# Attention weights transposed in fp32, both fp16 halves made from the blocks in PSUM, and two row buffers in turn

## What was changed

The row buffer `e` and the memory of `pb` become a pair of fp32 row buffers that alternate by tile; the buffer of the other tile serves as `win`. The two fp16 halves are no longer made from the whole row. TensorE transposes fp32 blocks of the row, four to a PSUM bank, ScalarE makes the high half from the bank, TensorE subtracts that half in the bank by a matmul with a scaled negative identity, and ScalarE makes the low half from what is left. The loops over tiles take two tiles a turn. The DMA scratch is made smaller.

```diff
-        win = pb[:, :, :].rearrange("p s n -> p (s n)").bitcast(F32)
+        pair = (e, pb[:, :, :].rearrange("p s n -> p (s n)").bitcast(F32))
...
+        unit32 = sb("unit32", [P, P])
+        minus = sb("minus", [P, P], F16)
...
+        wt = [accs[1], acc_x]
...
# ScalarE
             def take_weights(s, i):
                 wait(act, attn_ready, s * T + i)
-                flat = pt[:, :, :, :].rearrange("p s t c -> p (s t c)")
-                for g in range(PG):
-                    w = min(8 * P, 2 * NP - g * 8 * P)
-                    take_group((group(s, i, g), g), flat[:, g * 8 * P:g * 8 * P + w], w)
+                def part(g, half, arrived, taken):
+                    w = blocks(g) * P
+                    act.wait_ge(arrived, weights_group(s, i, g) + 1)
+                    act.activation(pt[:, half, 4 * g:4 * g + blocks(g), :].rearrange("p t c -> p (t c)"),
+                                   wt[g % 2][:, 0:w], ACT.Copy, scale=SCALE_P).then_inc(taken, 1)
+
+                for g in range(0, WG, 2):
+                    part(g, 0, wt_ready, wt_hi)
+                    if g + 1 < WG:
+                        part(g + 1, 0, wt_ready, wt_hi)
+                    part(g, 1, wt_rest, wt_lo)
+                    if g + 1 < WG:
+                        part(g + 1, 1, wt_rest, wt_lo)
                 act.drain().then_inc(pt_made, 1)
...
-                    for b in range(2):
-                        cols = slice(b * CH, (b + 1) * CH)
-                        act.wait_ge(kept_ready, 2 * (s * T + i) + b + 1)
-                        act.activation(pb[:, 0, cols], e[:, cols], ACT.Copy, scale=SCALE_P).then_inc(ph_done, 1)
...
# VectorE
-                wait(v, pt_made, s * T + i)
+                wait(v, wt_ready, WG * (s * T + i))
                 v.scalar_tensor_tensor(win[:, 0:NP], e[:, :], mid, e[:, :], ALU.is_le, ALU.mult,
...
-            def weights_lo(s, i):
-                for b in range(2):
-                    cols = slice(b * CH, (b + 1) * CH)
-                    v.wait_ge(ph_done, 2 * (s * T + i) + b + 1)
-                    v.scalar_tensor_tensor(pb[:, 1, cols], e[:, cols], SCALE_P, pb[:, 0, cols],
-                                           ALU.mult, ALU.subtract).then_inc(pl_done, 1)
...
                     norm_factor()
-                    weights_lo(s, i)
...
# TensorE
-            def attention(s, i):
-                pe.wait_ge(ph_done, 2 * (s * T + i + 1))
-                pe.wait_ge(pl_done, 2 * (s * T + i + 1))
-                for g in range(PG):
-                    start_group(group(s, i, g), g)
-                    for j in range(8 * g, min(8 * g + 8, 2 * T)):
-                        last = pe.transpose(tp[g % 2][:, (j % 8) * P:(j % 8 + 1) * P],
-                                            pb[:, j // T, (j % T) * P:(j % T + 1) * P], unit[:, :])
-                    last.then_inc(tp_ready, 1)
+            def attention(s, i, odd):
+                def turn(g):
+                    pe.wait_ge(kept_ready, 2 * (s * T + i) + (1 if 4 * g + 4 <= HALF else 2))
+                    if g > 1:
+                        pe.wait_ge(wt_lo, weights_group(s, i, g) - 1)
+                    for j in range(blocks(g)):
+                        kt = 4 * g + j
+                        last = mm(wt[g % 2][:, j * P:(j + 1) * P], pair[odd][:, kt * P:(kt + 1) * P], unit32[:, :],
+                                  is_transpose=True, start=(j == 0), stop=False, skip_group_check=True)
+                    last.then_inc(wt_ready, 1)
+
+                def less_hi(g):
+                    w = blocks(g) * P
+                    pe.wait_ge(wt_hi, weights_group(s, i, g) + 1)
+                    mm(wt[g % 2][:, 0:w], minus[:, :],
+                       pt[:, 0, 4 * g:4 * g + blocks(g), :].rearrange("p t c -> p (t c)"),
+                       start=False, stop=True, skip_group_check=True).then_inc(wt_rest, 1)
+
+                for g in range(0, WG, 2):
+                    turn(g)
+                    if g + 1 < WG:
+                        turn(g + 1)
+                    less_hi(g)
+                    if g + 1 < WG:
+                        less_hi(g + 1)
                 pe.wait_ge(pt_made, s * T + i + 1)
...
-    nc = bacc.Bacc("TRN2", target_bir_lowering=False, num_devices=1)
+    nc = bacc.Bacc("TRN2", target_bir_lowering=False, num_devices=1, dynamic_dma_scratch_size=1024)
```

More of the change, by code:

```diff
@@ L170, in graph_kernel @@
         flag_ready, flags_summed = sem("flag_ready"), sem("flags_summed")
-        kept_ready, ph_done, pl_done = sem("kept_ready"), sem("ph_done"), sem("pl_done")
+        kept_ready = sem("kept_ready")
+        wt_ready, wt_hi, wt_rest, wt_lo = sem("wt_ready"), sem("wt_hi"), sem("wt_rest"), sem("wt_lo")
         attn_ready, attn_taken = sem("attn_ready"), sem("attn_taken")
@@ L206, in split_no, with blocks, weights_group, group @@
             return chunk(pass_no - (1 if pass_no > 1 else 0), i, b)
-        PG = (2 * T + 7) // 8
+        WG = (T + 3) // 4
         UG = 3
[L211 to L218, removed]
+        def blocks(g):
+            return min(4, T - 4 * g)
+        def weights_group(s, i, g):
+            return WG * (s * T + i) + g
+        def group(i, g):
+            return UG * i + g
+        LAST_GROUP = UG * T
         def loaded(pass_no, i, b, pair=None):
@@ L376, in _ @@
             y_rows_out(T - 1)
-            dma_wait(sp, ph_done, 4 * T)
-            dma_wait(sp, pl_done, 4 * T)
+            dma_wait(sp, wt_ready, 2 * T * WG)
             for b in range(2):
@@ L411, in _ @@
             pool.memset(unit[:, :], 0.0)
+            pool.memset(unit32[:, :], 0.0)
+            pool.memset(minus[:, :], 0.0)
             pool.memset(m0h[:, :, D:D + 2], 1.0)
@@ L418, in _ @@
             pool.affine_select(out=unit[:, :], in_=unit[:, :], compare_op=ALU.not_equal, fill=1.0,
+                               base=0, pattern=[[-1, P]], channel_multiplier=1)
+            pool.affine_select(out=unit32[:, :], in_=unit32[:, :], compare_op=ALU.not_equal, fill=1.0,
+                               base=0, pattern=[[-1, P]], channel_multiplier=1)
+            pool.affine_select(out=minus[:, :], in_=minus[:, :], compare_op=ALU.not_equal, fill=-1 / SCALE_P,
                                base=0, pattern=[[-1, P]], channel_multiplier=1)
@@ L481, in take_operands @@
                 for g in range(UG):
-                    take_group((group(1, i, g, True), g), ut[:, g, :, :, :].rearrange("p s b c -> p (s b c)"))
+                    take_group((group(i, g), g), ut[:, g, :, :, :].rearrange("p s b c -> p (s b c)"))
             def take_xt(s):
@@ L510, in _, with scores @@
                     act.wait_ge(u_lo, 1)
-                def scores(i, s=s):
+                def scores(i, odd, s=s):
+                    e = pair[odd]
                     if s == 0:
@@ L524, in scores @@
                             take_operands(i - 1)
-                    for b in range(2):
-                        cols = slice(b * CH, (b + 1) * CH)
-                        act.wait_ge(kept_ready, 2 * (s * T + i) + b + 1)
-                        act.activation(pb[:, 0, cols], e[:, cols], ACT.Copy, scale=SCALE_P).then_inc(ph_done, 1)
[L529 to L532, removed]
+                scores(0, 0)
+                scores(1, 1)
+                with act.Fori(1, HALF) as j:
+                    scores(2 * j, 0)
+                    scores(2 * j + 1, 1)
                 take_weights(s, T - 1)
@@ L659, in projections, with take_logits @@
                                            ALU.mult, ALU.subtract).then_inc(prj_taken, 1)
-            def take_logits(s, i):
+            def take_logits(s, i, e):
                 v.drain()
@@ L672, in take_logits, with mass_above @@
                 ts(col["negmax"], col["negmax"], -1.0, None, ALU.mult).then_inc(negmax_ready, 1)
-            def mass_above(t, dst):
+            def mass_above(e, t, dst):
                 v.scalar_tensor_tensor(dump[:, 0:N], e[:, 0:N], t, e[:, 0:N], ALU.is_gt, ALU.mult, accum_out=dst)
@@ L708, in interpolate, with exact_path @@
                 v.drain()
-            def exact_path():
+            def exact_path(e):
                 v.memset(lf[:, 0:1], T_LOW)
@@ L720, in exact_path @@
                     v.drain()
-                    mass_above(mid, mass)
+                    mass_above(e, mid, mass)
                     compare()
@@ L726, in exact_path @@
                 v.tensor_copy(col["t"], hf[:, 0:1])
-                mass_above(hf[:, 0:1], col["Ft"])
+                mass_above(e, hf[:, 0:1], col["Ft"])
                 v.tensor_tensor(col["q1"], col["c"], col["Ft"], ALU.subtract)
@@ L740, in exact_path, with mark_equal @@
                 v.drain()
-            def mark_equal():
+            def mark_equal(e):
                 ts(dump[:, :], e[:, :], col["t"], 2.0, ALU.is_equal, ALU.mult)
@@ L749, in mark_equal, with drop_surplus, find_threshold @@
                 v.drain()
-            def drop_surplus():
```

(60 more changed lines are left out.)

## The program it belongs to

```python
def _adj_from_feats(Xa, W1, W2, W3):
    logits = (Xa @ W1) @ W2 @ (Xa @ W3).T
    idx = jnp.argsort(-logits, axis=1)
    vals = jnp.take_along_axis(logits, idx, axis=1)
    csum = jnp.cumsum(jax.nn.softmax(vals, axis=1), axis=1)
    k_i = jnp.sum(csum < 0.9, axis=1) + 1
    ...
    masked = jnp.where(keep, logits, -jnp.inf)
    return jax.nn.softmax(masked, axis=1)
for s in range(2):
    A = _adj_from_feats(Xa, W1, W2, W3)
    Xf = Rf @ Xf          # row-normalised adjacency
    Xb = Rb @ Xb          # column-normalised adjacency
    Xa = A @ Xa
    Z = Z + (Xf @ U1[s] + Xb @ U2[s] + Xa @ U3[s])
```

## The kernel as it stood

| what | value |
|---|---|
| time, median of 3 | 4835.0 us |
| span of the profiled execution | 4827.5 us |
| VectorE (DVE) busy | 3931.0 us, 81% |
| TensorE (PE) busy | 2910.7 us, 60% |
| ScalarE (ACT) busy | 1160.8 us, 24% |
| chain that ended last, by engine | DVE 56%, PE 23%, DVEq 11%, issue 9%, ACT 1% |
| window 200 to 1900 us (step 0) | PE 868.45, DVE 1456.93 us busy of 1700, granted clock 0.72 |
| window 2450 to 3950 us (step 1) | PE 822.15, DVE 1292.01 us busy of 1500, granted clock 0.73 |
| window 4000 to 4827 us (later layers) | PE 788.22, DVE 550.29 us busy of 827, granted clock 0.99 |
| logits matmul, 512 fp16 columns (L1217) | 538 ns mean of one |

### One profiled run, no edit

The page is one execution under the profiler, slowest core; times in us unless marked ns, Lnnn a source line. Parts: engine busy times, 40 slices in busy tenths (PEclk is TensorE's granted clock), DMA queues, the critical chain, the costliest instruction groups (busy, mean ns, idle before and its releaser), DMA issues.

```text
span 4827.5 us, 65059 instructions
## 1 busy us (share of the span) xinstructions
PE 2910.7 (60%) x21374; PEld 2122.9 (44%) x21374; DVE 3931.0 (81%) x7934; ACT 1160.8 (24%) x1173; POOL 220.3 (5%) x66
## 2 busy tenths in 40 slices
PE   2445555555555354656565556656565439999999
PEld 1333333344343222433333333334343338888888
DVE  4788888888888659988888888888888777767755
ACT  2222222322222221221212121212122112223333
POOL 0111111111111000000000000000000000000000
PEclk9877767777777676778777877777777769999999
DMA  3111111221111100001010101010010203335555
GB/s 121 57 59 59 59 59 59 67 74 63 59 59 59 60 19 18 29 32 35 26 34 26 34 26 37 22 37 29 30 34 32 102 29 120 120 120 163 169 186 181
DMA packets 124449, 314.40 MB, mean 65 GB/s; under 512 B 12160, under 2 KB 71040, under 8 KB 124288
## 3 DMA queue, kind: packets, MB, share of 16 engines
q1 hardware_dynamic: 124288, 312.85, 19.8%
HBM read 241.24 MB, written 61.34 MB: 63 GB/s over the span
## 4 chain that ended last, share of the span: by engine, by line
DVE 56%; PE 23%; DVEq 11%; issue 9%; ACT 1%; DMA 1%; SPq 0%; ACTq 0%
DVE dump L676 12%; DVE cand L814 5%; DVE pb L810 4%; DVE pb L755 4%; DVE dump L780 3%; DVE pb L896 2%; PE acc L1282 2%; PE acc L1284 2%; PE acc L1283 2%; PE acc_z L1282 2%; PE acc_z L1284 2%; PE acc_z L1283 2%; DVE srt L823 2%; DVE e L878 2%; DVE hist L795 2%
## 5 line engine op out<-in xcount | busy, mean ns | idle before, releaser
L676 DVE SCALAR_TENSOR_TENSOR dump<-e,hist 128x3327 f16<-128x3327 f32 x156 | 575.1, 3686 | 12.7 <-issue 0.4
L1217 PE MATMUL lg<-k_h,q_s 128*128 128x512 f16 (+1 forms) x364 | 195.7, 538 | 604.5 <-DVE e L583 593.5
L528 ACT ACTIVATE pb<-e 128x1664 f16<-128x1664 f32 x104 | 165.4, 1590 | 1261.2 <-DVEq L880 889.9
L1282 PE MATMUL acc<-m0h,a_h 128*128 128x257 f16 (+1 forms) x1352 | 371.6, 275 | 110.5 <-DVE m0l L1044 105.7
L1157 PE MATMUL acc_p<-m0h,pt 128*128 128x256 f16 x1352 | 389.6, 288 | 50.4 <-ACTq L476 50.4
L1158 PE MATMUL acc_p<-m0l,pt 128*128 128x256 f16 x1352 | 386.7, 286 | 0.0
L1159 PE MATMUL acc_p<-m0h,pt 128*128 128x256 f16 x1352 | 386.2, 286 | 0.0
L1284 PE MATMUL acc<-m0h,a_l 128*128 128x257 f16 (+1 forms) x1352 | 369.9, 274 | 0.0
L1283 PE MATMUL acc<-m0l,a_h 128*128 128x256 f16 x1352 | 368.6, 273 | 0.0
L1217 PEld LDWEIGHTS lg<-k_h,q_s 128*128 (+1 forms) x364 | 44.4, 122 | 718.5 <-DVE e L583 684.3
L1282 PE MATMUL acc<-wide,a_h 128*128 128x512 f16 (+1 forms) x1014 | 349.0, 344 | 8.2 <-DVE wide L1107 8.2
(11 more groups left out here) (261 smaller groups left out, 7556.9 us busy)
## 6 DMA issues: line engine op xcount, KB each, us to landing
a<-adj_t SPq DMA_DIRECT2D x104, 832.0 KB, 4.5
e<-adj_t SPq DMA_DIRECT2D x52, 832.0 KB, 4.4
da_h<-a_h SPq DMA_DIRECT2D x52, 416.0 KB, 7.3
da_l<-a_l SPq DMA_DIRECT2D x52, 416.0 KB, 8.7
a_h<-da_h SPq DMA_DIRECT2D x52, 416.0 KB, 3.3
a_l<-da_l SPq DMA_DIRECT2D x52, 416.0 KB, 3.9
a<-adj_n SPq DMA_DIRECT2D x26, 832.0 KB, 4.5
e<-adj_n SPq DMA_DIRECT2D x26, 832.0 KB, 4.6
```

The source lines that it names most:

```text
L676: v.scalar_tensor_tensor(dump[:, 0:N], e[:, 0:N], t, e[:, 0:N], ALU.is_gt, ALU.mult, accum_out=dst)
L1217: mm(lg[c % 3][:, 0:w], q_s[:, bass.ts(i, P)], k_h[:, c * LC:c * LC + w], start=True, stop=False)
L1282: mm(acc[:, 0:width], wh, mh, start=(pass_no > 1 and kt == 0), stop=False)
```

## Forecast, written ahead of the run

The prediction took VectorE to bound both attention steps, with TensorE and ScalarE partly idle. From 4835 us it took 196 for the low halves and added 10 for the exposed exchange: 4649, predicted as 4650 us, between 4622 and 4715.

## Measured

Run time went down by 3.0%.

The changed kernel takes 4692.2 us (median of 4 runs, 4688.9 to 4695.4) against 4836.0 us, a ratio of 0.970 with a 95% interval of 0.969 to 0.972: 143.8 us less.

A forecast was written before the change was run, and what follows sets the result against it.

The forecast's parts named there:

- The low-half pass that VectorE no longer makes: VectorE, both attention steps: 104 instructions of 1.888 us removed, 192.1 us in all, with almost no wait before them.
- all of it is on the path: 52 x (3.69 + 0.08): VectorE, between one tile's threshold and the next tile's logits: removing the low halves gains its full length, about 196 us.
- The longer exchange: TensorE and ScalarE, each tile: 9 or some 4 us more than today's 6.7 us, fitting into 11.5 us of slack.
- The estimate's two cases: TensorE's 26 fp32 transposes: each costs four fp16 ones (exchange 9 us longer) or one (some 4 us longer).
- The subtracting matmuls: TensorE, in the exchange: seven matmuls added, at 0.54 us or less.
- Five us behind the last tile of each step, 10 in all: End of each attention step: the exchange is exposed only behind the last tile, about 5 us twice.
- The forecast's slower case: Exchange doesn't overlap: 18 us longer, 7 beyond slack in 52 tiles, 364 us back, 5003 us; chance of slower 0.04.
- Its terms (11 + 3 + 8.4): Exchange without overlap: 11 us of transposes, 3 of subtraction, 8.4 of copies and handoffs, stated as 25 us.

## Looking back

### Why the prediction was right, and where its sum was off

The forecast was 4650 us, 4622 to 4715; measured were 4692.2. The direction and the main term held, and the sum was 42 us too low.

**The low-half pass that VectorE no longer makes is the main cause: right.** The prediction took 192.1 us of VectorE instructions and 4 us around them as gained, and 10 us as given back: 186 us. With VectorE's loops written out in both kernels, the change saves 4795.3 - 4605.6 = 189.7 us, and VectorE's busy time fell by 191.4 us. That leaves only a few us for all else that changed with it (the two-tile loops of ScalarE and TensorE, the smaller DMA scratch), which no run took apart.

**The step that failed is that the pass stood on the path in full and nothing else on VectorE changed ("all of it is on the path: 52 x (3.69 + 0.08)"), with no term for the loop that the change rebuilds.** The two buffers alternate, so VectorE's loop takes two tiles a turn. Written out, the changed kernel gains 86.6 us and the kernel before only 38.6 us, so the loop costs 48 us more than it did. 189.7 - 48.0 = 141.7 us is the gain; this holds by arithmetic and is no check of its own. The 2 us to the 143.8 measured at first are the difference between two medians of the kernel before, 4833.9 and 4836.0. Most of the 48 us is one gap: before the first logits copy of every second tile VectorE pauses 2.7 us in step 0 and 3.2 us in step 1, with no semaphore behind it, 62.8 us over the 21 times that the loop jumps back. Doubling the tiles per turn in the kernel before, and nothing else, makes a gap of 2.8 us in step 0 (4850.2 us against 4835.1).

What VectorE waits for there is most likely the first instructions of the body. Each of the 21 gaps has one packet of instructions inside it, which starts 0.6 to 1.4 us after VectorE's last instruction, and none of the other 31 tiles has one before its first copy. With VectorE's tiles written out, 43 such packets arrived between 200 and 1600 us, and none lay in a pause over 0.5 us. No run changed the fetch by itself, so this is inferred. The Trainium skill, Runtime: NRT & Kernel Launch, section Instruction fetch mechanics, says that a taken branch to a target outside the current window of two pages forces a fetch before execution goes on. The trace agrees in that packet and gap come together. Removing 75 to 90 instructions from the body left the gaps at 64.0 us, which neither confirms nor excludes the window.

**The gap of step 1 was hidden before, by the very pass that went.** In step 1 the pass was the last work of a tile. The kernel before already fetched instructions on every turn there, 86 packets between 2450 and 3900 us, with no pause over 0.8 us. Put back into the changed kernel as idle work, the pass cost 143.2 us instead of 192, and the gaps fell from 63.5 to 33.1 us: 30 us of the pass ran while the jump was under way anyway. Removing the last long instruction of a loop's body uncovers what the jump costs.

**The longer exchange fits into TensorE's idle time: right.** It was estimated at 4 to 9 us longer a tile against 11.5 us of slack. It grew by 2.8 us, from 6.7 to 9.5, less than either estimate, and TensorE still waits 10.5 and 8.9 us a tile for VectorE's flags. With every block transposed twice the kernel took only 8.9 us more. The estimate's two cases were an fp32 transpose at the cost of one fp16 transpose or of four; it was two (four fp32 blocks took 1.09 us and eight fp16 blocks 1.04, both at a granted clock of 0.50). The subtracting matmuls, put at 0.54 us or less from a mean that mixes 512 and 255 columns, took 0.61 us at that clock and 0.39 at the full one. That the exchange is short all the same comes from the overlap: ScalarE waits 1.8 of the 9.5 us for TensorE.

**Five us behind the last tile of each step, 10 in all: wrong in size.** VectorE's wait there went from 30.3 to 28.1 us for both steps together. TensorE no longer waits for the two half passes before it starts, which probably outweighs the longer exchange; no run separates the two. The forecast's slower case, 5003 us through an exchange that spills over, has nothing in these runs for it. Its terms (11 + 3 + 8.4) also add up to 22.4 us and not to the 25 stated.

**That 4692 lay in the range was in part luck.** The only ways to a longer time that the prediction names run through the exchange, and the exchange cost nothing. What brought the time up was the loop, which it doesn't mention.

### What to carry to other kernels

When a change doubles a loop's body (two buffers in turn do it), price the jump back as a term of its own, and look at what stands last in the body: a long instruction there hides the jump, and to remove it uncovers it. Here a Python loop in place of the device loop gave 86.6 us for one line, more than half of what the change itself brought. A pass on the engine that bounds the stage is worth its full length only if nothing else went on behind it; the idle time before the next instruction, taken apart by even and odd tiles, shows what was hidden.

### What the runs showed of the hardware that was not expected

- Transposing a 128x128 fp32 block costs TensorE about two fp16 blocks at the same clock. At a granted clock of 0.50 (1.2 GHz) four fp32 blocks took 1.09 us and eight fp16 blocks 1.04 us; at 1.00 (2.4 GHz) it was 0.60 and 0.62 us. Twenty-six more fp32 blocks a tile took only 1.7 us of TensorE's idle time, since part of them ran in its waits for ScalarE and the mean granted clock rose from 0.811 to 0.832.
- A jump back in VectorE's loop was nearly free with a body of 214 instructions (0.21 us before the next copy). It cost 2.7 us with 343 and with 418, and 3.2 us with 426 and with 516. With 3.69 us of work as the last thing of the body, the 3.2 us shrank to 0.23.
- Instruction packets that arrive in straight code cost next to nothing: 43 arrived in 1400 us of the changed kernel with VectorE's tiles written out, four of them in a pause of VectorE over 0.1 us, the longest 0.48 us.
- Code that is only jumped over isn't free: without the exact search, which never ran, the kernel was 28 us faster, about 0.5 us a tile.
